# Attention kernel: slots of four heads by two token pairs become slots of four heads by four token pairs

## Chip, cores and metric

The kernel runs on one core of one Trainium2 chip. The metric is device time in microseconds, the median of several executions. Engines are named as in the profile: PE (TensorE matmul), PEld (its weight loads), ACT (ScalarE), DVE (VectorE), POOL (GpSimd) and SP (the queue that issues the DMAs).

## What is computed

The input is 64 sequences of 64 tokens with 256 features and a context of the same shape. First comes a small channel attention (called z below). Then one transformer layer follows with two cross-attentions over the same context and a GELU MLP:

```python
def _cross_attention(q_in, kv_in, wq, bq, wk, bk, wv, bv, wo, bo, bias_k, bias_v):   # 16 heads of 128
    qh = (q_in @ wq + bq).reshape(b, q_len, H, K)
    kh = (kv_in @ wk + bk).reshape(b, t, H, K)
    vh = (kv_in @ wv + bv).reshape(b, t, H, K)
    kh = jnp.concatenate([kh, jnp.broadcast_to(bias_k, (b, 1, H, K))], axis=1)     # a 65th key
    vh = jnp.concatenate([vh, jnp.broadcast_to(bias_v, (b, 1, H, K))], axis=1)
    logits = jnp.einsum("bqhk,bthk->bhqt", qh, kh) / scale
    weights = jax.nn.softmax(logits, axis=-1)
    ctx = jnp.einsum("bhqt,bthk->bqhk", weights, vh).reshape(b, q_len, H * K)
    return ctx @ wo + bo
x = x + _cross_attention(_layer_norm(x, ...), xf_1, ...)       # first attention
x = x + _cross_attention(_layer_norm(x, ...), xf_2, ...)       # second attention
h = jax.nn.gelu(_layer_norm(x, ...) @ w_fc1 + b_fc1, approximate=False) @ w_fc2 + b_fc2
return x + h
```

## The kernel before

Each engine has its own hand-written instruction stream, and the streams meet at semaphores. The 4096 tokens form 8 blocks of 512 tokens, that is of 4 pairs of sequences. With two attentions there are 16 block passes, numbered g. A pass has 4 groups of 4 heads, and each group takes two half-slots, one for pairs 0 and 1 and one for pairs 2 and 3. So there are 8 half-slots in a pass and 128 in all, numbered U, with u = U % 8.

In a half-slot PE does, in this order: the logits of the half-slot in two runs of 64 x 64 matmuls (L1243) with the values of the half-slot before (L1259) between them; then six projections for later half-slots (`project`, L1144, six matmuls of 512 columns each: weights and activations are each split into a high and a low part and three products are summed); then the output product of the half-slot before (L1275, 24 matmuls of 256 columns). After a pass `finish` (L1285) adds the share of the bias value. Projections are named Q, K, V (queries, keys, values of one head or one pair), F (first MLP product), W and R (small transforms of bias rows and parameters).

The product of a projection waits in a PSUM bank until ACT has copied it out (`evac`). `bank_plan` writes two banks, `ps_pr`, in turn; `ps_c`, two other banks, belongs to the values. ACT copies each context product into `cx_hi` in a rounded form (L735), DVE takes the rest into `cx_lo` (L963), and the output product needs both. The softmax is a chain on DVE and ACT: maximum (L974), difference (L978), exponential (L747), sum, scale, two transposes (L992, L993), and four DMAs that bring the turned blocks to `pt_sb`.

Beside this loop lie pieces that are done once in a pass or only when the weights change. `ln_stats`, `rstd_of` (on POOL) and `ln_normalise` prepare the next pass's input on DVE at u = 2 and u = 3; the result is turned by DMA, and at u = 5 ACT scales and rounds it (`x_high`: h_raw L698, h_hi L701) and DVE takes the rest (`x_low`: h_lo L877). `SPLITS` says after which slot a quarter of a weight matrix is split: ACT rounds it (L638) and POOL takes the rest (L552, `w_lo`). The 65th key lies as a 65th column in `k_sb` and is written by POOL (`bias_columns`, L543).

After slot 127 the MLP follows: eight blocks of `m_fc1` (48 matmuls) and `m_fc2` (96 matmuls, L1321).

Of the kernel before, what the change touches and what calls it, by code (L numbers as in the profile page):

```python
# [59 lines left out]

RAW = 4
FIRST_TILES = (0, 1, 4, 5, 2, 3, 6, 7)
BIAS_ROWS = {0: 0, 1: 1, 2: 2, 4: 3, 61: 4, 63: 5, 65: 6, 67: 7}
# [42 lines left out]

# [1268 lines left out]
```

## Time and profile before

| | |
|---|---|
| median of 3 runs | 2082.89 us (2080.8 to 2087.56) |
| profiled execution, its own time | 2086.33 us |
| its span | 2084.7 us |
| PE busy | 2046.9 us, 98% |
| PEld busy | 1775.4 us, 85% |
| DVE busy | 1111.9 us, 53% |
| ACT busy | 1055.3 us, 51% |
| POOL busy | 307.4 us, 15% |
| mean granted TensorE clock | 0.997 of full speed |

The profile is that of one execution, 1.6 us of which lie outside the span. The z stage takes the first 191 us, the 128 half-slots run from there to about 1910 us, and the MLP fills the rest. Busy time of a matmul is modelled: neighbouring matmuls overlap in the rows, so the distance from one start to the next tells what a matmul costs.

### The profile page before, as it was taken

How to read it: one execution, taken by the hardware profiler on the slowest of the kernel's cores; microseconds unless marked ns; L12 is line 12 of the kernel's file. 1: busy time of each engine (PE TensorE's matmuls, PEld its weight loads, DVE VectorE, ACT ScalarE, POOL GpSimd, SP SyncE). 2: the span in 40 equal slices, each digit the busy share in tenths (PEclk: the TensorE clock that was granted, in tenths of full speed). 3: DMA queues.
4: the chain of work that ended last, by engine and by line, in shares of the span. 5: the costliest groups of instructions: out<-in, count | busy, mean ns of one | idle time of the engine just before them, and what ended most of it. 6: DMA issues, size and time to landing. Idle time of an engine off the chain costs nothing.

```text
span 2084.7 us, 61754 instructions
## 1 busy us (share of the span) xinstructions
PE 2046.9 (98%) x27403; PEld 1775.4 (85%) x27403; DVE 1111.9 (53%) x2134; ACT 1055.3 (51%) x1861; POOL 307.4 (15%) x275
## 2 busy tenths in 40 slices
PE   8988999999999999999999999999999999998999
PEld 5776888888888888888888888888888888887998
DVE  6895755454545454544555444444454545455564
ACT  6886454444444444445554444444444444444654
POOL 6882310000000000001320000000000000111121
PEclk9999999999999999999999999999999999999999
DMA  4532111111111111113421111111111111223432
GB/s 142 185 85 65 24 41 41 43 42 43 42 44 42 42 41 36 43 43 104 121 64 42 44 42 43 42 44 42 42 42 44 42 44 42 55 55 89 135 107 71
DMA packets 317683, 125.01 MB, mean 60 GB/s; under 512 B 253004, under 2 KB 302570, under 8 KB 317418
## 3 DMA queue, kind: packets, MB, share of 16 engines
q1 hardware_dynamic: 317418, 121.07, 22.3%
q8 instruction: 216, 3.54, 0.7%
q14 instruction: 49, 0.40, 0.1%
HBM read 73.83 MB, written 29.36 MB: 49 GB/s over the span
## 4 chain that ended last, share of the span: by engine, by line
PE 92%; DVE 3%; POOL 3%; issue 1%; ACT 1%; DMA 0%; SPq 0%; DVEq 0%; ACTq 0%; POOLq 0%
PE ps_pr L1144 55%; PE ps_o L1275 17%; PE ps_l L1243 7%; PE ps_c L1259 6%; PE ps_o L1321 4%; POOL z_xn L529 1%; PE ps_l L1101 1%; POOL z_sn L530 1%; DVE z_nmx L817 1%; PE ps_o L1136 1%; PE ps_pr L1091 1%; POOL z_rs L525 0%; DVE s_sb L989 0%; PE ps_o L1285 0%; DVE z_p L823 0%
## 5 line engine op out<-in xcount | busy, mean ns | idle before, releaser
L974 DVE TENSOR_REDUCE small<-ps_l 128x8 f32<-128x520 f32 x128 | 89.6, 700 | 593.4 <-PE ps_l L1243 593.4
L735 ACT ACTIVATE cx_hi<-ps_c 128x512 fp32r<-128x512 f32 x254 | 137.9, 595 | 404.7 <-PE ps_c L1259 404.7
L1275 PE MATMUL ps_o<-w_hi_o,cx_hi 128*128 128x256 f32 x1016 | 286.4, 282 | 4.8 <-DVE cx_lo L963 4.8
L1275 PE MATMUL ps_o<-w_lo_o,cx_hi 128*128 128x256 f32 x1016 | 285.5, 281 | 0.0
L1275 PE MATMUL ps_o<-w_hi_o,cx_lo 128*128 128x256 f32 x1016 | 285.0, 280 | 0.0
L658 ACT ACTIVATE k_sb<-ps_pr,prm 128x512 f32<-128x512 f32 x256 | 176.3, 689 | 172.6 <-PE ps_pr L1144 172.6
L1144 PE MATMUL ps_pr<-h_hi,w_hi_q 128*128 128x512 f32 x640 | 257.6, 403 | 2.7 <-DVE h_lo L877 1.2
L1144 PE MATMUL ps_pr<-h_hi,w_lo_q 128*128 128x512 f32 x640 | 250.1, 391 | 0.0
L654 ACT ACTIVATE q_sb<-ps_pr,prm 128x512 f32<-128x512 f32 x256 | 176.5, 690 | 143.9 <-PE ps_pr L1144 140.6
L1144 PE MATMUL ps_pr<-h_lo,w_hi_q 128*128 128x512 f32 x640 | 249.1, 389 | 0.0
L662 ACT ACTIVATE v_sb<-ps_pr 128x512 f32<-128x512 f32 x256 | 153.2, 598 | 175.7 <-PE ps_pr L1144 175.7
L1144 PE MATMUL ps_pr<-w_hi_v,c_hi 128*128 128x512 f32 x512 | 207.0, 404 | 0.0
L1275 PEld LDWEIGHTS ps_o<-w_hi_o,cx_hi 128*128 128x128 f32 x1016 | 192.1, 189 | 13.3 <-issue 4.8
L1144 PE MATMUL ps_pr<-w_hi_v,c_lo 128*128 128x512 f32 x512 | 200.1, 391 | 0.0
L1144 PE MATMUL ps_pr<-w_lo_v,c_hi 128*128 128x512 f32 x512 | 199.4, 389 | 0.0
L1144 PE MATMUL ps_pr<-c_hi,w_hi_k 128*128 128x512 f32 x512 | 199.3, 389 | 0.0
L1144 PE MATMUL ps_pr<-c_hi,w_lo_k 128*128 128x512 f32 x512 | 199.3, 389 | 0.0
L1144 PE MATMUL ps_pr<-c_lo,w_hi_k 128*128 128x512 f32 x512 | 199.2, 389 | 0.0
L1275 PEld LDWEIGHTS ps_o<-w_lo_o,cx_hi 128*128 128x128 f32 x1016 | 192.5, 189 | 4.7
L1275 PEld LDWEIGHTS ps_o<-w_hi_o,cx_lo 128*128 128x128 f32 x1016 | 192.3, 189 | 0.0
L1243 PE MATMUL ps_l<-k_sb,q_sb 64*64 64x65 f32 x8192 | 172.0, 221 | 0.9 <-issue 0.8
L983 DVE TENSOR_REDUCE small<-s_sb 128x8 f32<-128x520 f32 x128 | 89.0, 695 | 150.7 <-ACT s_sb L747 150.7
(155 smaller groups left out, 3828.2 us busy)
## 6 DMA issues: line engine op xcount, KB each, us to landing
x_st<-x_scratch SPq DMA_DIRECT2D x41, 512.0 KB, 3.8
pt_sb<-s_sb SPq DMA_DIRECT2D x512, 32.0 KB, 2.0
x_turned<-x_st SPq DMA_DIRECT2D x68, 128.0 KB
x_t<-x_turned SPq DMA_DIRECT2D x17, 512.0 KB, 3.7
ct_st<-ctx_t SPq DMA_DIRECT2D x16, 512.0 KB, 4.7
x_scratch<-x_st SPq DMA_DIRECT2D x16, 512.0 KB, 3.0
w_raw_q<-weights SPq DMA_DIRECT2D x12, 512.0 KB, 5.4
z_x<-x SPq DMA_DIRECT2D x32, 128.0 KB, 2.3
```

The source lines that it names most:

```text
L529: e.tensor_scalar(z_xn[:], z_x[:, i % ZX, :], z_mv[:, par, 0, 0:1], z_rs[:, par, 0:1], ALU.subtract, ALU.mult).then_inc(S.z_norm_x, 1)
L654: e.activation(q_sb[:, place(idx), :], ps_pr[bank][:], ACT.Identity, bias=parameter(0, layer)[:, head:head + 1]).then_inc(S.q_ev, 1)
L658: e.activation(k_sb[:, idx % HG, :, 0:Q], ps_pr[bank][:].rearrange("p (a c) -> p a c", c=Q), ACT.Identity, bias=parameter(1, layer)[:, hea ...
L662: e.activation(v_sb[:, idx % PAIRS, :], ps_pr[bank][:], ACT.Copy).then_inc(S.v_ev, 1)
L735: e.activation(by_batch(context(U)[0], b), ps_c[b][:].rearrange("p (s q) -> p s q", q=Q), ACT.Copy).then_inc(S.cxhi_done, 1)
L974: e.reduce_max(four(mx), logits, AX.X).then_inc(S.max_done, 1)
L983: e.reduce_sum(sm, s_sb[:], AX.X).then_inc(S.sum_done, 1)
L1144: ins = e.matmul(dst, a, b, start=(n == 0), stop=(n == len(terms) - 1))
L1243: ins = e.matmul(ps_l[64 * b:64 * b + 64, i, KEYS * j:KEYS * j + KEYS], q_sb[rows, place(HG * n + j), t:t + Q], k_sb[rows, j, 2 * (p0 + i) ...
L1259: ins = e.matmul(ps_c[b][64 * c:64 * c + 64, o:o + Q], v_sb[r, p0 + i, k:k + 64], pt_sb[r, HG * i + hh, :], start=True, stop=True, skip_gr ...
L1275: ins = e.matmul(ps_o[ph][:, D * i:D * i + D], a[:, i, P * hh:P * hh + P], b[:, hg, D * hh:D * hh + D], start=(hg == 0 and i == 0 and hh = ...
L1321: ins = e.matmul(ps_o[p // 2][:, D * (p % 2):D * (p % 2) + D], g[:, j, t], w, start=(p % 2 == 0 and j == 0 and n == 0), stop=(j == FT - 1 ...
```

## The change

A slot now covers all four pairs of a head group, so `STEPS` is 4 and there are 64 slots; u = U % 4. In a slot PE does: values of the previous slot for pairs 0 and 1, logits, values for pairs 2 and 3, logits, four V projections, output of pairs 0 and 1, four Q projections, output of pairs 2 and 3, four K projections (then W or R, and `finish` at u = 0).

The bias key is no longer a 65th column: it is subtracted from the key bias when the parameters are loaded (one DVE operation behind R), which shifts all logits of a query by the same amount, and the 65th logit becomes zero. DVE therefore takes the maximum with zero and writes the negated maximum as the 65th entry. `bias_columns` on POOL goes.

The four banks `ps_pr` and `ps_c` form one ring, `ps`, for context products (C in the plan) and projections alike. Each use waits for the copy-out of the use four places earlier: the first V projection waits for `cx_lo` of the first context product. There are two context buffers, and the MLP uses the ring of four too. DVE does `cx_lo` at the start of a slot instead of behind the softmax. The layer norm's three pieces lie at u = 1, `x_high` and `x_low` at u = 2, behind all else in the slot. `SPLITS` has the same weights in half as many slots.

```diff
-STEPS = 2 * GROUPS
+STEPS = GROUPS
...
-BIAS_ROWS = {0: 0, 1: 1, 2: 2, 4: 3, 61: 4, 63: 5, 65: 6, 67: 7}
-PARAMETERS = {59: 1, 123: 2}
+
+
+BIAS_ROWS = {0: 0, 1: 1, 2: 2, 3: 3, 30: 4, 31: 5, 32: 6, 33: 7}
+PARAMETERS = {29: 1, 61: 2}
+PROLOGUE = [("Q", n) for n in range(HG)] + [("K", n) for n in range(HG)]
+
+
+def values_of(U, half):
...
+    return [("C", 4 * U + 2 * half + b) for b in range(2)]
...
 def projections(U):
-    n, ph = U // 2, U % 2
-    at = HG * n + HG
-    if U < LAST - 2:
-        uses = ([("V", HG * n + p) for p in range(PAIRS)] + [("Q", at), ("Q", at + 1)] if ph == 0
...
-    elif U == LAST - 2:
-        uses = [("V", HG * n + p) for p in range(PAIRS)] + [("F", 0), ("F", 1)]
+    uses = [("V", HG * U + p) for p in range(PAIRS)]
+    if U < LAST - 1:
+        uses = uses + [("Q", HG * U + HG + h) for h in range(HG)] + [("K", HG * U + HG + h) for h in range(HG)]
     else:
-        uses = [("F", j) for j in range(2, 6)]
+        uses = uses + [("F", j) for j in range(4)]
     if U in BIAS_ROWS:
         uses = uses + [("W", BIAS_ROWS[U])]
     if U in PARAMETERS:
         uses = uses + [("R", PARAMETERS[U])]
-    if U == LAST - 1:
-        uses = uses + [("F", 6), ("F", 7)]
     return uses
...
 def bank_plan():
 
-    seq = list(PROLOGUE)
-    for U in range(LAST):
-        seq += projections(U)
-    return {use: (n % 2, seq[n - 2] if n > 1 else None) for n, use in enumerate(seq)}
+
+    plan, held = {}, {}
+
+    def add(use, bank):
+        plan[use] = bank, held.get(bank)
+        held[bank] = use
+
+    for n, use in enumerate(PROLOGUE):
+        add(use, n % 2)
+    n = 2
+    for U in range(LAST + 1):
+        uses = values_of(U - 1, 0) + values_of(U - 1, 1) if U > 0 else []
+        uses = uses + (projections(U) if U < LAST else [("F", j) for j in range(4, FT)])
+        for use in uses:
+            add(use, n % 4)
+            n += 1
+    return plan
...
-SPLITS = {0: [("v", 1), ("o", 0)], 1: [("k", 2)], 2: [("q", 3), ("v", 2), ("o", 1)], 3: [("k", 3), ("o", 2)], 4: [("v", 3)], 5: [("o", 3)],
-          57: [("q", 0)], 58: [("k", 0), ("v", 0)], 59: [("q", 1)], 60: [("k", 1), ("v", 1)], 61: [("q", 2)],
-          62: [("k", 2), ("v", 2), ("o", 0)], 63: [("q", 3)], 64: [("k", 3), ("v", 3), ("o", 1)], 66: [("o", 2)], 68: [("o", 3)],
-          121: [("q", 0)], 123: [("q", 1)], 125: [("q", 2)], 127: [("q", 3)]}
-
+SPLITS = {0: [("v", 1), ("k", 2), ("o", 0)], 1: [("q", 3), ("v", 2), ("k", 3), ("o", 1)], 2: [("v", 3), ("o", 2)], 3: [("o", 3)],
+          28: [("q", 0), ("k", 0)], 29: [("v", 0), ("q", 1), ("k", 1)], 30: [("v", 1), ("q", 2), ("k", 2)],
+          31: [("q", 3), ("k", 3), ("v", 2), ("o", 0)], 32: [("v", 3), ("o", 1)], 33: [("o", 2)], 34: [("o", 3)],
+          60: [("q", 0)], 61: [("q", 1)], 62: [("q", 2)], 63: [("q", 3)]}
...
+            def context_high_of(U, half, b):
+                e.wait_ge(S.pv_done, 2 * U + (half + 1))
+                ge(e, S.o_done, 2 * U + half - 1)
+                bank = PLAN[("C", 4 * U + 2 * half + b)][0]
+                e.activation(by_batch(cx_hi[half], b), ps[bank][:].rearrange("p (s q) -> p s q", q=Q), ACT.Copy).then_inc(S.cxhi_done, 1)
+
+            def contexts_high(U):
+                for half in range(2):
+                    for b in range(2):
+                        context_high_of(U, half, b)
...
             def super_slot(U):
                 g, u = U // STEPS, U % STEPS
                 uses = projections(U)
                 if U >= 1:
-                    context_high_of(U - 1, 0)
-                    context_high_of(U - 1, 1)
-
-                if U < LAST - 1:
-                    evac(uses[0])
+                    contexts_high(U - 1)
+
+                evac(uses[0])
+                evac(uses[1])
                 e.wait_ge(S.sub_done, U + 1)
                 e.activation(s_sb[:], s_sb[:], ACT.Exp, scale=SCALE).then_inc(S.exp_done, 1)
+                evac(uses[2])
+                evac(uses[3])
+                if u == 3 and g + 1 < ALL:
+                    context_high(g + 1)
+                if u == 0 and g > 0:
+                    bias_high(g - 1)
                 if U < LAST - 1:
-                    for n, use in enumerate(uses[1:]):
+                    for use in uses[4:]:
                         evac(use)
...
-                if u == 5:
+                if u == 2:
                     x_high(g + 1)
-                if u == 6 and g + 1 < ALL:
-                    context_high(g + 1)
                 for n, group in SPLITS.get(U, []):
                     split_high(n, group, stage_of(U))
 
             for U in range(LAST):
                 super_slot(U)
...
+                    ins = e.tensor_copy(prm[:, idx % 2, :], (ps[bank][:, 0:PRM] if idx else ps_o[1][:, 256:256 + PRM]))
+                    if idx == LAYERS:
+                        ins.then_inc(S.prm_ok, 1)
+                    else:
+                        ins.then_inc(S.prm_raw, 1)
+                        e.wait_ge(S.prm_raw, idx + 1)
+
+                        e.tensor_tensor(parameter(1, idx), parameter(1, idx), parameter(2, idx), ALU.subtract).then_inc(S.prm_ok, 1)
...
+            def contexts_low(U):
+                for half in range(2):
+                    for b in range(2):
+                        e.wait_ge(S.cxhi_done, 4 * U + 2 * half + (b + 1))
+                        bank = PLAN[("C", 4 * U + 2 * half + b)][0]
+                        hi, lo = by_batch(cx_hi[half], b), by_batch(cx_lo[half], b)
+                        e.tensor_tensor(lo, ps[bank][:].rearrange("p (s q) -> p s q", q=Q), hi.bitcast(F32), ALU.subtract).then_inc(S.cxlo_done, 1)
...
             def super_slot(U):
                 g, u = U // STEPS, U % STEPS
-                hg, ph = u // 2, u % 2
+                if u == 1 and g > 0:
+                    x_out(g - 1)
+                if U >= 1:
+                    contexts_low(U - 1)
+
                 e.wait_ge(S.qk_done, U + 1)
-                e.reduce_max(four(mx), logits, AX.X).then_inc(S.max_done, 1)
+                e.reduce_max(mx, logits, AX.X).then_inc(S.max_done, 1)
                 e.wait_ge(S.max_done, U + 1)
+                e.tensor_scalar(mx, mx, 0.0, None, ALU.max).then_inc(S.mxz_done, 1)
+                e.wait_ge(S.mxz_done, U + 1)
                 if U > 0:
                     e.wait_ge(pt_ld[(U - 1) % 2], ((U - 1) // 2 + 1) * 64)
-                e.tensor_tensor(s_sb[:].rearrange("p (a h) c -> p a h c", a=2), logits,
-                                four(mx).unsqueeze(3).to_broadcast([P, 2, HG, KEYS]), ALU.subtract).then_inc(S.sub_done, 1)
-                if u == 1 and g > 0:
-                    x_out(g - 1)
+                e.tensor_scalar(s_sb[:, :, Q], mx, -1.0, None, ALU.mult)
+                e.tensor_tensor(s_sb[:, :, 0:Q], logits, mx.unsqueeze(2).to_broadcast([P, PAIRS * HG, Q]), ALU.subtract).then_inc(S.sub_done, 1)
...
+                ge(e, S.pv_done, 2 * U)
                 e.transpose(pt_sb[:], s_sb[:, :, 0:Q])
                 e.transpose(s_sb[:, :, 0:Q], s_sb[:, :, 0:Q]).then_inc(S.turned, 1)
...
-                if U >= 1:
-                    context_low_of(U - 1)
                 if u == 0 and g > 0:
                     bias_low(g - 1)
                 for use in projections(U):
-                    if use[0] != "F":
+                    if use[0] in "WR":
                         evac(use)
+                if u == 1:
+                    ln_stats(g + 1)
+                    ln_normalise(g + 1)
+                if g + 1 == ALL and u == 2:
+                    m_stats(1)
+                    m_normalise(1)
                 if u == 2:
-                    ln_stats(g + 1)
-                if u == 3:
-                    ln_normalise(g + 1)
-                if g + 1 == ALL and u == 4:
-                    m_stats(1)
-                if g + 1 == ALL and u == 5:
-                    m_normalise(1)
-                if u == 5:
                     x_low(g + 1)
...
 
 
-                n, p0 = U // 2, 2 * (U % 2)
                 if half == 0:
-                    e.wait_ge(S.q_ev, HG * n + HG)
-                    e.wait_ge(S.k_ev, HG * n + HG)
-                    e.wait_ge(S.bias_col, n + 1)
+                    e.wait_ge(S.q_ev, HG * U + HG)
+                    e.wait_ge(S.k_ev, HG * U + HG)
...
+                for x in range(2):
+                    for j in range(HG):
+                        for b in range(2):
+                            for r in range(2):
+                                i = r ^ half
+                                rows, pair, o = slice(64 * r, 64 * r + 64), 2 * i + x, Q * (HG * x + j)
+                                t = P * pair + Q * b
+                                ins = e.matmul(ps_l[64 * b:64 * b + 64, i, o:o + Q], q_sb[rows, j, t:t + Q], k_sb[rows, j, 2 * pair + b, :],
+                                               start=(half == 0 and x == 0 and j == 0), stop=(half == 1), skip_group_check=True)
                 ins.then_inc(S.qk_done if half else S.half_done, 1)
...
+            def values(U, half):
+
                 e.wait_ge(pt_ld[U % 2], (U // 2 + 1) * 64)
-                e.wait_ge(S.v_ev, PAIRS * n + (p0 + 2))
-                ge(e, S.cxlo_done, 2 * U)
+                e.wait_ge(S.v_ev, PAIRS * U + PAIRS)
+                banks = [PLAN[use][0] for use in values_of(U, half)]
+                for use in values_of(U, half):
+                    if PLAN[use][1] is not None:
+                        e.wait_ge(*evac_of(PLAN[use][1]))
...
-            for U in range(LAST - 1):
+            for U in range(LAST):
+                if U > 0:
+                    values(U - 1, 0)
                 logits(U, 0)
                 if U > 0:
-                    values(U - 1)
+                    values(U - 1, 1)
                 logits(U, 1)
-                for use in projections(U):
+                uses = projections(U)
+                for use in uses[0:4]:
                     project(use)
-                if U >= 1:
-                    output(U - 1)
+                if U > 0:
+                    output(U - 1, 0)
+                for use in uses[4:8]:
+                    project(use)
+                if U > 0:
+                    output(U - 1, 1)
+                for use in uses[8:]:
+                    project(use)
                 if U % STEPS == 0 and U > 0:
                     finish(U // STEPS - 1)
...
+            values(LAST - 1, 0)
+            values(LAST - 1, 1)
+            for j in range(4, 6):
+                project(("F", j))
+            output(LAST - 1, 0)
+            output(LAST - 1, 1)
             finish(ALL - 1)
+            for j in range(6, FT):
+                project(("F", j))
...
-                        e.wait_ge(S.m_gelu, b * FT + (j - 1))
-                        m_fc1(b, j, (j + M_BANK) % 2)
+                        e.wait_ge(S.m_gelu, b * FT + j - 3)
+                        m_fc1(b, j, (j + M_BANK) % 4)
```

Three places of the program orders. The first is ACT where `x_high` of a pass stands, in the kernel before (half-slots u = 5 and 6) and then in the changed one (slots u = 2 and 3).

```order
L747 ACTIVATE s_sb<-s_sb 128x520
L654 ACTIVATE q_sb<-ps_pr,prm 128x512
L658 ACTIVATE k_sb<-ps_pr,prm 128x8x64 x4
L698 ACTIVATE h_raw<-x_t,prm 128x512 x2
L701 ACTIVATE h_hi<-h_raw 128x1024
L735 ACTIVATE cx_hi<-ps_c 128x8x64 x2
L662 ACTIVATE v_sb<-ps_pr 128x512
```

```order
L623 ACTIVATE q_sb<-ps_pr,prm 128x512 x2
L627 ACTIVATE k_sb<-ps_c,prm 128x512 x2
L627 ACTIVATE k_sb<-ps_pr,prm 128x512 x2
L658 ACTIVATE h_raw<-x_t,prm 128x512 x2
L661 ACTIVATE h_hi<-h_raw 128x1024
L693 ACTIVATE cx_hi<-ps_c 128x8x64 x2
L693 ACTIVATE cx_hi<-ps_pr 128x8x64 x2
L631 ACTIVATE v_sb<-ps_c 128x512 x2
```

In both `x_high` lies between the key copies and the context copies. What moved is on PE, which is the second place: the start of a half-slot before, and the start of a slot after (the row L1158 is a W, which only eight slots have).

```order
L1275 MATMUL ps_o<-w_lo_o,cx_hi 128x256
L1275 MATMUL ps_o<-w_hi_o,cx_lo 128x256
L1243 MATMUL ps_l<-k_sb,q_sb 64x65 x16
L1259 MATMUL ps_c<-pt_sb,v_sb 64x64 x32
L1243 MATMUL ps_l<-k_sb,q_sb 64x65 x16
L1144 MATMUL ps_pr<-h_hi,w_hi_q 128x512
```

```order
L1112 MATMUL ps_c<-c_lo,w_hi_k 128x512
L1112 MATMUL ps_c<-c_hi,w_lo_k 128x512
L1158 MATMUL ps_c<-w_raw_o,lmat 17x256 x4
L1228 MATMUL ps_pr<-pt_sb,v_sb 64x64 x32
L1211 MATMUL ps_l<-k_sb,q_sb 64x64 x32
L1228 MATMUL ps_c<-pt_sb,v_sb 64x64 x32
L1211 MATMUL ps_l<-k_sb,q_sb 64x64 x32
L1112 MATMUL ps_pr<-w_hi_v,c_hi 128x512
```

Before, an output product of 24 matmuls lay between the last key projection and the short matmuls; now the short matmuls follow the key projections at once, and the first V projection, whose bank is that of the first context product, follows the short ones. The third place is DVE around the one-off work R of the second attention's parameters, first before (half-slot 59), then after (from the end of slot 29 into slot 30).

```order
L993 STREAM_TRANSPOSE s_sb<-s_sb 128x8x64
L963 TENSOR_TENSOR cx_lo<-ps_c,cx_hi 128x8x64 x2
L889 COPY prm<-ps_pr 128x84
L893 TENSOR_TENSOR lmat<-prm 128x16
L895 COPY lmat<-prm 128x16
L846 TENSOR_SCALAR x_st<-x_st,mv,rstd 128x256 x4
L850 STREAM_TRANSPOSE x_st<-x_st 128x1024
L974 TENSOR_REDUCE small<-ps_l 128x8
```

```order
L963 STREAM_TRANSPOSE s_sb<-s_sb 128x16x64
L846 COPY prm<-ps_c 128x84
L853 TENSOR_TENSOR prm<-prm 128x16
L857 TENSOR_TENSOR lmat<-prm 128x16
L859 COPY lmat<-prm 128x16
L793 BN_STATS st_52<-x_st 128x6 x4
L797 BN_AGGR mv<-st_52 128x2 x4
L803 TENSOR_SCALAR x_st<-x_st,mv,rstd 128x256 x4
L807 STREAM_TRANSPOSE x_st<-x_st 128x1024
L929 TENSOR_TENSOR cx_lo<-ps_c,cx_hi 128x8x64
```

Before, `cx_lo` came ahead of the R work and the normalising, and the statistics a half-slot earlier; now the R work, the whole layer norm and only then `cx_lo` follow each other. With W in the place of R the same holds in slots 1 and 33.

## Rows read from the trace of the kernel before

**Rows 1.** Chain that ended last, shares of the span by engine (page, part 4).

```profile
PE 92%; DVE 3%; POOL 3%; issue 1%; ACT 1%; DMA 0%; SPq 0%; DVEq 0%; ACTq 0%; POOLq 0%
```

**Rows 2.** Busy us of each engine in one pass: stretch, length, engines, clock, DMA.

```profile
343.45:449.77 106.32, 106.32 (x1509) 93.13 (x1509) 51.89 (x98) 49.19 (x79) 4.59 (x7) 1.00 0.18 42
```

**Rows 3.** The chain in order of time, MLP: start, us, piece.

```profile
1926.50 10.90 PE ps_pr L1144 x48
1937.40 11.20 PE ps_o L1321 x96
```

**Rows 4.** Timeline of PE around the short matmuls: start, us, instruction, [idle before].

```profile
354.58 0.70 PE L1243 MATMUL ps_l<-k_sb,q_sb 64*64 64x65 f32 x32
355.10 1.11 PE L1259 MATMUL ps_c<-pt_sb,v_sb 64*64 64x64 f32 x64
356.03 0.65 PE L1243 MATMUL ps_l<-k_sb,q_sb 64*64 64x65 f32 x32
356.61 0.50 PE L1144 MATMUL ps_pr<-w_hi_v,c_hi 128*128 128x512 f32 x1
```

**Rows 5.** Timeline, last key projection and `x_high` of the last pass.

```profile
1871.17 0.39 PE L1144 MATMUL ps_pr<-c_hi,w_lo_k 128*128 128x512 f32 x1
...
1871.60 0.69 ACT L658 ACTIVATE k_sb<-ps_pr,prm 128x512 f32<-128x512 f32 x1 [0.67 <-PE ps_pr L1144]
...
1872.19 1.51 ACT L698 ACTIVATE h_raw<-x_t,prm 128x512 f32<-128x512 f32 x2
...
1873.73 1.06 ACT L701 ACTIVATE h_hi<-h_raw 128x1024 fp32r<-128x1024 f32 x1
...
1874.69 1.04 ACT L638 ACTIVATE w_hi_q<-w_raw_q 128x1024 fp32r<-128x1024 f32 x1
...
1874.82 1.23 DVE L877 TENSOR_TENSOR h_lo<-h_raw,h_hi 128x1024 fp32r<-128x1024 f32 x1 [1.95 <-ACT h_hi L701]
```

**Rows 6.** Values and context copies: two rows of the timeline, one group by line.

```profile
1006.37 1.11 PE L1259 MATMUL ps_c<-pt_sb,v_sb 64*64 64x64 f32 x64
...
1007.55 1.08 ACT L735 ACTIVATE cx_hi<-ps_c 128x512 fp32r<-128x512 f32 x2 [1.81 <-PE ps_c L1259]
...
L963 DVE TENSOR_TENSOR cx_lo<-ps_c,cx_hi 128x512 fp32r<-128x512 f32 x254 | 158.8, 663 | 0.0
```

**Rows 7.** Timeline, W and the layer norm's statistics in the first pass.

```profile
227.86 1.78 DVE L903 TENSOR_TENSOR bw_f<-ps_pr,bw_f 17x256 f32<-17x256 f32 x4 [1.98 <-PE ps_pr L1190]
229.56 1.39 DVE L836 BATCH_NORM_STATS2 st<-x_st 128x6 f32<-128x256 f32 x4
...
231.78 1.03 POOL L536 TENSOR_TENSOR rstd<-rstd,mhalf 128x4 f32<-128x4 f32 x1
```

**Rows 8.** Timeline of DVE and of POOL, layer norm beside weight splits, first pass.

```profile
242.87 5.64 DVE L846 TENSOR_SCALAR x_st<-x_st,mv,rstd 128x256 f32<-128x256 f32 x4
248.54 1.25 DVE L850 STREAM_TRANSPOSE x_st<-x_st 128x1024 f32<-128x1024 f32 x1
...
242.95 2.38 POOL L552 TENSOR_TENSOR w_lo_k<-w_raw_k,w_hi_k 128x1024 fp32r<-128x1024 f32 x1 [2.42 <-ACT w_hi_k L638]
245.29 2.42 POOL L552 TENSOR_TENSOR w_lo_o<-w_raw_o,w_hi_o 128x1024 fp32r<-128x1024 f32 x1
```

**Rows 9.** What PE waited for, whole span: us in total, times, longest.

```profile
PE ps_o L1275 <- DVE cx_lo L963: 4.8, 3, 2.1
...
PE ps_o L1321 <- issue: 3.3, 1, 3.3
...
PE ps_c L1259 <- DMA pt_sb<-s_sb: 1.0, 1, 1.0
```

**Rows 10.** Two waits on PE's timeline, and a stretch behind the second: busy, clock.

```profile
169.37 1.09 PE L1101 MATMUL ps_l<-z_mm,z_mn 64*64 64x256 f32 x16 [1.49 <-ACT z_p L607]
...
243.09 0.35 PE L1275 MATMUL ps_o<-w_hi_o,cx_hi 128*128 128x256 f32 x1 [1.89 <-DVE cx_lo L963]
...
244.00:248.00 4.00, 4.00 (x47) 0.57 0.10 17
```

More of the change, by code:

```diff
@@ L149, in build @@
     prm, _ = sp.put("prm", [P, 2, PRM])
-    small, _ = sp.put("small", [P, 3, 2 * HG])
+    small, _ = sp.put("small", [P, 3, PAIRS * HG])
     mx, sm, rc = small[:, 0, :], small[:, 1, :], small[:, 2, :]
@@ L189, in build @@
     cx_at = sp.at + W_OFF + OFF
-    cx_hi, _ = sp.put("cx_hi", [P, 2, HG * P], F32R, cx_at)
-    cx_lo, _ = sp.put("cx_lo", [P, 2, HG * P], F32R, cx_at + PART)
-    sp.at = cx_at + 2 * PART
-    k_sb, _ = sp.put("k_sb", [P, HG, 2 * PAIRS, KEYS])
-    s_sb, _ = sp.put("s_sb", [P, 2 * HG, KEYS])
+    cx_hi = [sp.put("cx_hi", [P, 2, HG * P], F32R, cx_at + 2 * PART * half)[0] for half in range(2)]
+    cx_lo = [sp.put("cx_lo", [P, 2, HG * P], F32R, cx_at + 2 * PART * half + PART)[0] for half in range(2)]
+    sp.at = cx_at + 4 * PART
+    k_sb, _ = sp.put("k_sb", [P, HG, 2 * PAIRS, Q])
+    s_sb, _ = sp.put("s_sb", [P, PAIRS * HG, KEYS])
     pbt_sb, _ = sp.put("pbt_sb", [P, TOK], F32R)
@@ L238, in build @@
     b2_bc, _ = sp.put("b2_bc", [P, D], F32, w_at["v"] + 10240)
-    last_hi, _ = sp.put("last_hi", [P, 2, HG * P], F32R, w_at["v"] + 16384 + W_OFF + OFF)
-    last_lo, _ = sp.put("last_lo", [P, 2, HG * P], F32R, w_at["v"] + 20480 + W_OFF + OFF)
-    def context(U):
-        return (last_hi, last_lo) if U == LAST - 1 else (cx_hi, cx_lo)
     def by_batch(t, b):
@@ L653, in evac @@
                         e.wait_ge(S.z_vmm, ZPAIRS)
[L654 removed]
+                    e.activation(q_sb[:, idx % HG, :], ps[bank][:], ACT.Identity,
                                  bias=parameter(0, layer)[:, head:head + 1]).then_inc(S.q_ev, 1)
@@ L1194, in m_fc1 @@
             def m_fc1(b, j, bank):
-                three(ps_pr[bank][:], [(cols("q", c, j), (h_hi[:, c, :], h_lo[:, c, :])) for c in range(DC)]).then_inc(S.m_fc1, 1)
+                three(ps[bank][:], [(cols("q", c, j), (h_hi[:, c, :], h_lo[:, c, :])) for c in range(DC)]).then_inc(S.m_fc1, 1)
             z_project(0)
@@ L1257, in values, with output @@
                             for b in range(2):
-                                r, o, k = slice(64 * b, 64 * b + 64), Q * (HG * i + hh), K * hh + 64 * c
-                                ins = e.matmul(ps_c[b][64 * c:64 * c + 64, o:o + Q], v_sb[r, p0 + i, k:k + 64], pt_sb[r, HG * i + hh, :],
+                                r, o, k, pair = slice(64 * b, 64 * b + 64), Q * (HG * i + hh), K * hh + 64 * c, 2 * half + i
+                                ins = e.matmul(ps[banks[b]][64 * c:64 * c + 64, o:o + Q], v_sb[r, pair, k:k + 64], pt_sb[r, HG * pair + hh, :],
                                                start=True, stop=True, skip_group_check=True)
                 ins.then_inc(S.pv_done, 1)
-            def output(U):
+            def output(U, half):
                 g, u = U // STEPS, U % STEPS
-                hg, ph = u // 2, u % 2
-                if g % BLOCKS == 0 and ph == 0:
-                    e.wait_ge(S.wo_ok, g // BLOCKS * GROUPS + (hg + 1))
+                if g % BLOCKS == 0 and half == 0:
+                    e.wait_ge(S.wo_ok, g // BLOCKS * GROUPS + (u + 1))
                 if u == 0:
                     ge(e, S.xout_done, g)
-                e.wait_ge(S.cxlo_done, 2 * U + 2)
-                hi, lo = context(U)
+                e.wait_ge(S.cxlo_done, 4 * U + 2 * half + 2)
+                hi, lo = cx_hi[half], cx_lo[half]
                 for i in range(2):
@@ L1274, in output @@
                         for n, (a, b) in enumerate(((hi, w_hi["o"]), (hi, w_lo["o"]), (lo, w_hi["o"]))):
-                            ins = e.matmul(ps_o[ph][:, D * i:D * i + D], a[:, i, P * hh:P * hh + P], b[:, hg, D * hh:D * hh + D],
-                                           start=(hg == 0 and i == 0 and hh == 0 and n == 0), stop=False, skip_group_check=True)
+                            ins = e.matmul(ps_o[half][:, D * i:D * i + D], a[:, i, P * hh:P * hh + P], b[:, u, D * hh:D * hh + D],
+                                           start=(u == 0 and i == 0 and hh == 0 and n == 0), stop=False, skip_group_check=True)
                 ins.then_inc(S.o_done, 1)
@@ L1339, in _ @@
                     for p in range(2):
-                        m_fc2(b, p, tiles(b)[first:end])
+                        m_fc2(b, p, range(first, end))
                 for p in range(2, PAIRS):
```

173 lines of the change are left out of this document (49 added, 124 removed).

## Prediction

> **What bounds the kernel now.** I read the chain of work that ended last first: 92% of it is PE [rows 1]. Then I took one whole pass of the attention by stretches: PE is busy 106.32 of 106.32 us at the full clock, while DVE and ACT are busy only 51.89 and 49.19 us [rows 2]. So in the steady state nothing but PE counts, and there are two questions: does the change shorten PE's own work, and does it make PE wait where now it doesn't?
>
> PE's own work is read from distances between starts. In the chain, 48 matmuls of 512 columns take 10.90 us, 0.227 each, and 96 of 256 columns take 11.20, 0.117 each [rows 3]. Between 355.10 and 356.03 lie the 64 value instructions, 0.93 us or 14.5 ns each; the logits have as many per half-slot [rows 4]. A half-slot is 106.32/8 = 13.29 us, less an eighth of `finish` (4 x 0.117): 13.23. Its parts at these rates are 36 x 0.227 + 24 x 0.117 + 128 x 0.0145 = 8.17 + 2.81 + 1.86 = 12.84. So 0.39 us of a half-slot is spent on getting into and out of the short matmuls: they start late, and the last ones run empty before the wide ones begin.
>
> Last, PE's waits: 4.8 + 3.3 + 1.0 = 9.1 us in five waits, all in the first pass or at the end [rows 9], and what the clock does behind them. After a wait of 1.89 us at 243.09 the granted clock fell to 1.2 GHz: over the 4 us from 244 its mean is 0.57, so 0.43 x 4 = 1.7 us are lost besides. After a wait of 1.49 us at 169.37 it did not fall [rows 10].
>
> **What the change removes.** One entry into the short matmuls instead of two in the same work: 64 x 0.39 = **25 us** gained. Bounds: nothing, if the cost grows with the length of the run; not more, since the other 64 entries stay. I take 25, since the short rate in the middle of a run shows no such cost. The 65th column gives no sum of its own: 64 columns more or less than 65 is 1/65 of 8192 x 14.5 ns, under 2 us, and values of 64 columns cost no less than logits of 65 [rows 4]. `bias_columns` on POOL and half of DVE's and ACT's fixed costs go; neither engine is waited for in the steady state, so nothing is gained.
>
> The waits of the first pass and the end should go: at the end the values of the last slot come after four MLP products and an output, and two more MLP products lie behind `finish`, so the last residual hides behind them. I remove 9.1 us and three falls of the clock, 9.1 + 3 x 1.7 = **14 us**, and put back 0.6 us at the end for the first context product.
>
> **What it adds: a wait of the first V projection.** In the new ring its bank is held by the first context product, until `cx_lo` of that is done. Put t = 0 at the first short matmul of a slot; the last key projection started about 0.3 us earlier. The four short runs take 4 x 0.93 + 0.2, so V could start at t = 3.9. In a plain slot the first values are seen by ACT 1.18 us after their start (1006.37 to 1007.55), one copy takes 0.6, `cx_lo` 0.66 [rows 6], with the hand-overs done at 2.6: no wait. The logits need the last key copy: it starts 0.43 us after that matmul and takes 0.69 [rows 5], so it ends at 0.8, and the values cover it until 0.93. That is tight; a hand-over 0.1 us longer would cost 64 x 0.1 = 6 us.
>
> In the slot behind `x_high` it is different. Before, the output product (2.8 us) lay between the last key projection and the short matmuls; it covered `x_high`. Now it doesn't. By the last pass [rows 5]: key copy at t = 0.12, h_raw 0.59 later (1871.60 to 1872.19), h_hi 1.54 later at 2.25, h_lo on DVE 1.09 later at 3.34, 1.23 long, to 4.55. DVE does `cx_lo` only then, 0.66, and with 0.1 for the hand-over V starts at 5.3: a wait of 1.4 us. This happens once a pass. Weight splits lengthen it, for ACT's 1.04 us each come ahead of the context copies too.
> - 12 slots with `x_high` alone: 12 x 1.4 = 16.8.
> - `x_high` and 1, 1, 2 or 3 splits (slots behind 62, 34, 2 and 30; the last two have a W, which gives 0.6 back): ACT is free at 3.2 + 1.0 each, and 1.4 later V can start: 1.7 + 1.7 + 2.2 + 3.1 = 8.7.
> - 3 or 4 splits alone (behind 0 and 31): 0.6 + 1.6 = 2.2.
>
> **What it adds: the layer norm in front of `cx_lo`.** Normally the layer norm (u = 1) runs in the second half of its slot, when DVE is idle. But DVE's stream has W or R ahead of it, and these come from PE at the very end of the slot. So in slots 1, 29, 33 and 61 statistics, normalising and transpose move into the next slot, in front of `cx_lo`. From the first statistic to rstd are 231.78 + 1.03 - 229.56 = 3.25 us, W takes 1.78 [rows 7], the transpose 1.25 [rows 8]. In all four the program order also has weight splits on POOL right behind rstd, and normalising beside splits is slow: four operations took 5.64 us, from 242.87, while POOL ran two splits of 2.4 us from 242.95 to 247.71 [rows 8]; one operation goes through with each split, the rest in 0.35 each. So normalising beside n splits takes 2.38n + 0.35(4 - n). With W or R at 1.9, 1.0, 2.9 and 0.35 (small copies estimated at 0.2 to 0.3 each), 3.25, that, and 2.05 for transpose, `cx_lo` and hand-over:
> - behind 1 (4 splits): 1.9 + 3.25 + 9.5 + 2.05 = 16.7, wait 12.8
> - behind 29 (3): 1.0 + 3.25 + 7.5 + 2.05 = 13.8, wait 9.9
> - behind 33 (1): 2.9 + 3.25 + 3.4 + 2.05 = 11.6, wait 7.7
> - behind 61 (1): 0.35 + 3.25 + 3.4 + 2.05 = 9.05, wait 5.2
>
> Sum 35.6. Bounds: nothing for POOL's part gives 6.0 (the V weights of that slot are themselves the second split) + 3.9 + 5.7 + 3.2 = 18.8.
>
> Beside that row stands the Trainium skill, "SBUF — State Buffer", section "Who interferes with whom": VectorE and GpSimd share a port pair as an exclusive lock, and whoever issues first holds it for the whole instruction. By it the four normalising operations would go first if they issue first, one split less is waited for in each of the four slots, and the sum would be 4 x 2.4 - 4 x 0.35 = 8 us shorter. The row shows DVE starting 0.08 us earlier and held all the same.
>
> The long waits also cost clock, as at 243.09: I count six (these four and those of 2.2 and 3.1), 6 x 1.7 = **10 us**. Waits of 1.4 to 1.7 I count without a fall, by the 1.49 of [rows 10].
>
> **Sum.** Waits 16.8 + 8.7 + 2.2 + 35.6 + 0.6 = 64; clock 10; gained 25 and 14: +35 us. The profiled execution took 2086.3 us (span 2084.7 and 1.6 around it), so it would become 2121. It stood 3.4 us over the median of the runs, so I put the median at 2082.9 + 35 = **2118 us**, 1.7% slower.
>
> **Rivals.**
> - *POOL doesn't hold DVE, or DVE's operations go first*: 35.6 becomes 18.8, or 27.6 with one split less in each of the four slots; the time 2101 to 2110. For it: POOL's spans are rough, and nothing shows which of the two comes first behind rstd. Against: two operations of one row held one after the other.
> - *The clock falls behind the short waits too.* 14 waits of 1.4 to 1.7 us, each 1.7 more: +24, 2142. For it: 1.89 was enough. Against: 1.49 was not.
> - *The entry cost grows with the run, so the 25 us are not gained*: the change doesn't do what it says; 2143. Against: the start of a run is late only once.
> - *Faster: aligned keys of 64 columns make each logits instruction cheaper.* It has to give back 35 us over 8192 instructions, 4.3 of 14.5 ns, to break even; at half the cost, 59 us, the time is 2059. Against: the values are 64 wide and contiguous now, and take the full 14.5 ns.
> - *No change*: V's wait is covered by something I don't see, the gain pays for the rest: 2080 to 2088.
>
> **Chances.** About 6 us (0.3%) is what a measurement here can tell from no change. My forecast has 0.57, the held DVE not holding 0.12, the clock 0.13, no gain 0.07, other slower outcomes 0.02; no change 0.04, faster 0.05. The range 2095 to 2146 takes in the first four. Faster by over 0.3%: 0.05; within: 0.04; slower: 0.91.
>
> **What will show it.** A plain slot of 26.1 us instead of 2 x 13.23; PE's waits for `cx_lo`, 1.4 us once a pass; waits of 5 to 13 us behind slots 1, 29, 33 and 61, with normalising operations of some 2.4 us in the first two; the clock at 0.5 behind those. I am wrong if V waits in plain slots too, if the logits wait for the key copy, or if `x_high` starts before the last key copy.

## The result, and the profile after

The changed kernel takes **2179.6 us** (median of 4 runs, 2177.2 to 2184.5) against 2085.2 of the kernel before on the same chip: ratio 1.0457, 95% interval 1.0428 to 1.0487. It is slower, as forecast, but by 94 us, not by 35, and outside the range of 2095 to 2146.

Three lines of the changed kernel's page (busy time, granted clock in 40 slices, chain by engine):

```profile
PE 2050.4 (94%) x27403; PEld 1776.5 (81%) x27403; DVE 1074.9 (49%) x1752; ACT 1039.8 (48%) x1793; POOL 301.5 (14%) x211
PEclk9999899999999999999899999999999999999999
PE 86%; issue 6%; DVE 4%; POOL 3%; ACT 1%; DMA 0%; SPq 0%; DVEq 0%; POOLq 0%; ACTq 0%
```

PE's share of the chain fell from 92% [rows 1] to 86%. Most of what took its place is "issue", 6% now and 1% before: time in which PE waited for nothing that the profile can name. PE's waits over the whole span (total, times, longest):

```profile
PE ps_l L1211 <- issue: 36.9, 28, 2.7
PE ps_pr L1112 <- DVE cx_lo L929: 17.9, 4, 12.4
PE ps_c L1112 <- DVE cx_lo L929: 17.9, 5, 8.2
PE ps_pr L1228 <- issue: 17.8, 16, 1.6
PE ps_c L1228 <- issue: 8.7, 7, 1.6
```

L1228 are the values, L1211 the logits: 63.4 us of nameless waits inside the short matmuls. The kernel before has a single one there, ahead of its first logits:

```profile
PE ps_l L1243 <- issue: 0.8, 1, 0.8
```

Beside them stand the forecast waits for `cx_lo`, 35.8 us. Two neighbouring plain slots, without and with a nameless wait (stretch, length, busy time, clock):

```profile
446.69:472.89 26.20, 26.20 (x377) 22.98 (x376) 15.94 (x29) 10.68 (x17) 1.26 (x2) 1.00 0.30 72
472.89:500.56 27.67, 26.44 (x378) 23.09 (x377) 10.36 (x14) 11.04 (x17) 0.00 (x0) 1.00 0.12 31
```

The first is the forecast slot of 26.1 us. The second is what most others are like. PE's timeline at the second one's start:

```profile
472.89 1.16 PE L1228 MATMUL ps_c<-pt_sb,v_sb 64*64 64x64 f32 x64
473.88 1.11 PE L1211 MATMUL ps_l<-k_sb,q_sb 64*64 64x64 f32 x64
474.81 0.53 PE L1228 MATMUL ps_pr<-pt_sb,v_sb 64*64 64x64 f32 x21
476.57 0.85 PE L1228 MATMUL ps_pr<-pt_sb,v_sb 64*64 64x64 f32 x42 [1.23 <-issue]
```

PE stops after the 21st of 64 value matmuls. No semaphore is waited for there: the program has its waits ahead of the first of them. So by the program neither bank, key copy nor probabilities can be late. I numbered all of TensorE's instructions: a weight load and a matmul for each that the timeline counts, and the instructions that only wait. 55 of the 63 slots with four short runs have such a stop (in slots 4, 5, 6 and 50 it falls on the first V projection, right behind the burst), and it ends each time at an instruction whose number is 192 to 195 above a multiple of 256. In the program the place wanders: values in slots 10 to 21, logits in 22 to 49, values again from 55.

### The profile page after: what moved, and what is told of

It is laid out like the page before. It is cut to its first block, busy times and chain, and to the rows that moved or that the text cites. A ratio compares the mean times of both kernels' runs of the same rounds, so it can differ in the third digit from the quotient of the medians.

```text
span 2182.9 us, 60738 instructions
## 1 busy us (share of the span) xinstructions
PE 2050.4 (94%) x27403; PEld 1776.5 (81%) x27403; DVE 1074.9 (49%) x1752; ACT 1039.8 (48%) x1793; POOL 301.5 (14%) x211
## 4 chain that ended last, share of the span: by engine, by line
PE 86%; issue 6%; DVE 4%; POOL 3%; ACT 1%; DMA 0%; SPq 0%; DVEq 0%; POOLq 0%; ACTq 0%
PE ps_c L1112 26%; PE ps_pr L1112 26%; PE ps_o L1243 16%; PE ps_l L1211 5%; PE ps_o L1295 4%; PE ps_c L1228 3%; PE ps_pr L1228 2%; POOL z_xn L509 1%; POOL z_sn L510 1%; PE ps_l L1069 1%; DVE x_st L803 1%; DVE z_nmx L774 1%; PE ps_o L1104 1%; PE ps_pr L1059 0%; POOL z_rs L505 0%
## 5 line engine op out<-in xcount | busy, mean ns | idle before, releaser
L627 ACT ACTIVATE k_sb<-ps_c,prm 128x512 f32<-128x512 f32 x126 | 86.8, 689 | 245.8 <-PE ps_c L1112 245.8
L623 ACT ACTIVATE q_sb<-ps_c,prm 128x512 f32<-128x512 f32 x126 | 87.0, 690 | 219.1 <-PE ps_c L1112 219.1
L1211 PE MATMUL ps_l<-k_sb,q_sb 64*64 64x64 f32 x8192 | 153.3, 219 | 37.8 <-issue 36.9
L1211 PEld LDWEIGHTS ps_l<-k_sb,q_sb 64*64 64x64 f32 x8192 | 138.7, 135 | 42.2 <-issue 42.0
L623 ACT ACTIVATE q_sb<-ps_pr,prm 128x512 f32<-128x512 f32 x130 | 89.7, 690 | 96.8 <-PE ps_pr L1112 96.8
L1228 PE MATMUL ps_pr<-pt_sb,v_sb 64*64 64x64 f32 x4096 | 116.0, 221 | 17.9 <-issue 17.8
L1112 PE MATMUL ps_pr<-h_hi,w_hi_q 128*128 128x512 f32 x324 | 126.7, 391 | 1.7 <-DVE h_lo L834 1.2
L1112 PE MATMUL ps_c<-w_hi_v,c_hi 128*128 128x512 f32 x256 | 109.2, 426 | 18.3 <-DVE cx_lo L929 17.9
L1112 PE MATMUL ps_pr<-h_lo,w_hi_q 128*128 128x512 f32 x324 | 126.3, 390 | 0.0
L1112 PE MATMUL ps_pr<-h_hi,w_lo_q 128*128 128x512 f32 x324 | 126.2, 390 | 0.0
```

The lines of the kernel that those rows point to most:

```text
L623: e.activation(q_sb[:, idx % HG, :], ps[bank][:], ACT.Identity, bias=parameter(0, layer)[:, head:head + 1]).then_inc(S.q_ev, 1)
L627: e.activation(k_sb[:, idx % HG, :, :], ps[bank][:].rearrange("p (a c) -> p a c", c=Q), ACT.Identity, bias=parameter(1, layer)[:, head:hea ...
L1112: ins = e.matmul(dst, a, b, start=(n == 0), stop=(n == len(terms) - 1))
L1211: ins = e.matmul(ps_l[64 * b:64 * b + 64, i, o:o + Q], q_sb[rows, j, t:t + Q], k_sb[rows, j, 2 * pair + b, :], start=(half == 0 and x == 0 ...
L1228: ins = e.matmul(ps[banks[b]][64 * c:64 * c + 64, o:o + Q], v_sb[r, pair, k:k + 64], pt_sb[r, HG * pair + hh, :], start=True, stop=True, s ...
```

## The experiments

**Theory A**: the stop is TensorE's instruction supply. The page of either kernel has one queue of instructions with 216 transfers of 16 KB in the span:

```profile
q8 instruction: 216, 3.54, 0.7%
```

55,410 TensorE instructions over 216 transfers are about 256 each. A plain slot of 757 to 767 instructions is three such blocks, and its four runs of short matmuls, 512 instructions in 4 us, are two of them. **Rival B**: a semaphore's wait inside the slot that the profile doesn't name. The forecast's own terms (norm, input) are tested beside them.

**The place of the blocks.** Only instructions that wait for something long done are added, in slots 9 to 29 and 40 to 62, so that there the blocks keep the place that they have in slots 8 and 9 (`PAD` mostly holds 9, 11, 9 and 1 by turns; two waits make one instruction):

```
-for use in uses[4:8]:
+for n, use in enumerate(uses[4:8]):
+    for _ in range(2 * ((PAD.get(U, 0) + n) // 4)):
+        e.wait_ge(S.ident_ok, 1)
     project(use)
```

> The changed kernel with 320 more TensorE instructions, each only a wait for a semaphore that was raised at the start: 9, 11, 9 and 1 of them ahead of the query projections of slots 9 to 29 and 40 to 62, so that every one of these slots is exactly 768 instructions (three blocks of 256, 16 KB) long. The order of the work, its banks and its waits are those of the changed kernel. Theory A (the stall inside the short matmuls is TensorE's instruction supply: one block of 16 KB lands, the next is asked for only as a block is entered, and 512 instructions in 4 us outrun it; where a border between blocks falls in the burst decides, and slots 8 and 9 of the changed kernel, whose burst starts 158 instructions behind a multiple of 256 by the profile's count, have no stall): these 45 slots keep the place of slots 8 and 9 and lose their stall, 52 us in the sum of the profile's gaps, less up to 12 us that come out where the ScalarE pass over the next input had been hidden under a stall; 2128 to 2142 us. Rival B (the stall is a wait of the second values for a bank, the keys' copy or the probabilities): instructions that only wait for something done change nothing, 2178 to 2186 us.

Measured 2133.0 us (2126.9 to 2135.2), 1.0238 of the kernel before (1.0210 to 1.0265): 47 us come from 320 more instructions, and rival B falls. A plain slot, and one behind an input's pass (stretches, as above):

```profile
474.74:500.90 26.16, 26.16 (x378) 22.89 (x377) 10.36 (x14) 11.04 (x17) 0.00 (x0) 1.00 0.14 32
500.90:528.31 27.41, 26.18 (x377) 22.88 (x376) 11.59 (x16) 14.12 (x21) 3.19 (x1) 1.00 0.21 52
```

PE's timeline where the burst of the second ends:

```profile
503.75 1.13 PE L1212 MATMUL ps_l<-k_sb,q_sb 64*64 64x64 f32 x64
506.10 0.50 PE L1113 MATMUL ps_c<-w_hi_v,c_hi 128*128 128x512 f32 x1 [1.23 <-DVE cx_lo L930]
```

The slots behind padded ones take 26.1 to 26.9 us, but for those behind 29 and 61 and every fourth one, in which the wait behind `x_high` now stands bare: about 1.2 us, which I forecast at 1.4. In the changed kernel the supply's stop hid it in all but two plain slots (7 and 51).

**Two bursts.** The first two V projections go between the first values and logits and the second (TensorE's part of the edit; the order of the copies and of the four banks follows it):

```
 logits(U, 0)
+for use in uses[0:2]:
+    project(use)
 if U > 0:
     values(U - 1, 1)
 logits(U, 1)
-for use in uses[0:4]:
+for use in uses[2:4]:
     project(use)
```

> The changed kernel with the first two value projections between the first values and logits (256 instructions) and the second values and logits (256 instructions); ScalarE and VectorE evacuate in that order and the rotation of the four banks follows it. Theory A (instruction supply): no stretch of short matmuls holds a whole block of 256 instructions any more, so nearly all of the 67 us of stalls without a releaser go; back come a second entry into the short matmuls in each slot (63 x 0.2 to 0.4 = 13 to 25 us) and up to 14 us of the input's ScalarE pass that the stall had covered: 2125 to 2150 us. Rival B (a semaphore's wait inside the slot): the same waits stand in the same order, the second entry is added, 2190 to 2206 us.

Measured 2147.9 us (2146.5 to 2150.9), 1.0314 (1.0296 to 1.0332): theory A. Of the nameless stops four are left, 4.6 us. One slot, from second burst to second burst:

```profile
348.20:374.69 26.49, 26.49 (x377) 22.88 (x376) 14.66 (x27) 11.15 (x17) 1.27 (x2) 1.00 0.24 52
```

26.49 us with two entries against 26.16 with one: an entry costs 0.33 us, not 0.39, and what was gained by joining the half-slots (2 x 13.23 = 26.46 before) is just given back.

**The layer norm first.**

```
+if u == 1:
+    ln_stats(g + 1)
+    ln_normalise(g + 1)
 for use in projections(U):
     if use[0] in "WR":
         evac(use)
-if u == 1:
-    ln_stats(g + 1)
-    ln_normalise(g + 1)
```

> The changed kernel with one thing moved on VectorE: the layer norm of the next input stands ahead of the copy of the bias weights or parameters, not behind it. Theory A: the four long waits of TensorE for the contexts' low parts, 12.4, 8.2, 6.5 and 3.4 us behind slots 1, 29, 33 and 61, go, with about 2 us of half clock behind each: 38 us less, 2138 to 2146 us; the stalls inside the short matmuls stay as they are. Rival: the norm is late because its input or the GpSimd engine's power operation is late, and only changes its place: 2165 to 2185 us.

Measured 2144.9 us (2144.1 to 2147.7), 1.0300 (1.0283 to 1.0317): 34.7 us less. Waits for `cx_lo` go from 35.8 to 5.1 us (3.5 for `ps_c`, as below, and 1.6 for `ps_pr`), and the supply's stops stay (61.4 us):

```profile
PE ps_l L1211 <- issue: 38.2, 28, 2.4
PE ps_pr L1228 <- issue: 15.5, 15, 1.6
PE ps_c L1228 <- issue: 7.7, 8, 1.4
...
PE ps_c L1112 <- DVE cx_lo L929: 3.5, 4, 1.2
```

**The supply by itself.** 1024 short matmuls, each with its weight load, behind the last one of the changed kernel, without a wait.

```
+for x in range(32):
+    for j in range(HG):
+        for b in range(2):
+            for r in range(2):
+                rows, o = slice(64 * r, 64 * r + 64), Q * (HG * (x % 2) + j)
+                e.matmul(ps_l[64 * b:64 * b + 64, r, o:o + Q], ident[rows, 0:Q], ident[rows, 0:Q], start=True, stop=True, skip_group_check=True)
```

> The changed kernel with 1024 short matmuls of the same shape (64 x 64, f32, with their weight loads: 2048 instructions) behind TensorE's last one, without any wait and into a bank that is no longer read; the output does not depend on them. Theory A (instruction supply): the first one or two blocks of 256 instructions run at the 14.7 ns a matmul of the kernel's bursts, each later block of 128 matmuls takes 3.3 to 3.8 us, the least distance of two fetches in the trace; 24 to 29 us for all, with six or seven gaps of 1.3 to 1.8 us at equal distances of 256 instructions. Rival B (there is no limit of supply): 15 us without a gap.

A single execution: 2204.1 us. PE's timeline:

```profile
2175.20 2.68 PE L1322 MATMUL ps_l<-ident 64*64 64x64 f32 x168
2178.85 2.10 PE L1322 MATMUL ps_l<-ident 64*64 64x64 f32 x128 [0.96 <-issue]
2182.32 2.09 PE L1322 MATMUL ps_l<-ident 64*64 64x64 f32 x128 [1.38 <-issue]
2186.06 2.09 PE L1322 MATMUL ps_l<-ident 64*64 64x64 f32 x128 [1.65 <-issue]
2189.81 2.09 PE L1322 MATMUL ps_l<-ident 64*64 64x64 f32 x128 [1.65 <-issue]
2193.28 2.09 PE L1322 MATMUL ps_l<-ident 64*64 64x64 f32 x128 [1.38 <-issue]
2197.03 2.09 PE L1322 MATMUL ps_l<-ident 64*64 64x64 f32 x128 [1.65 <-issue]
2200.49 1.51 PE L1322 MATMUL ps_l<-ident 64*64 64x64 f32 x88 [1.38 <-issue]
```

The queue of instructions from 2174 us to the end, eight transfers for 2048 instructions:

```profile
q8 instruction: 8, 0.13, 1.8%
```

Every 128 matmuls, that is 256 instructions, PE stops; a block takes 3.46 to 3.75 us from start to start, 2.1 of it work. All take 26.8 us where the pace inside a block would give 15. This is the disputed cost bare. The start times of the transfers show the turn that theory A names: each time PE goes on 2.2 to 2.7 us after a transfer has begun, and the next transfer begins only 1.1 to 1.6 us after that.

**All three together**: the padding, the norm first, and `x_high` taken from the end of the slot to ScalarE's pause behind the last query copy (its transfer is issued ahead of the probabilities').

```
-for use in uses[4:]:
+for n, use in enumerate(uses[4:]):
     evac(use)
-if u == 2:
-    x_high(g + 1)
+    if u == 2 and n == 3:
+        x_high(g + 1)
```

> The padded kernel (slots 9 to 29 and 40 to 62 of exactly 768 instructions) with the layer norm ahead of the bias weights' copy, and with ScalarE's pass over the next input taken from the end of its slot into the 3.5 us in which ScalarE waits between the query and the key copies (its transfer is issued ahead of the probabilities'). Theory A (three separate costs that add): 2133 less 35 (the norm, as measured alone) less 16 (13 waits of 1.23 us, in each slot behind an input's pass, which the padded kernel shows bare): 2076 to 2088 us, that is what the kernel before takes or a little less. Rival C (the waits cover one another, so that each fix alone showed the whole of a shared cost): 2095 to 2115 us.

Measured 2079.0 us (2075.9 to 2085.1, 12 runs) against 2083.4 of the kernel before on that chip, 0.9980 (0.9968 to 0.9991): the costs add. With these three the changed kernel is 0.2% below the kernel before; the interval ends just short of 1, and 4 us are less than the 6 that I had called the least that can be told from no change. PE is busy 98% of the span, the clock stays at 2.4 GHz through the attention, and of waits for `cx_lo` 3.7 us are left. Two lines of its page:

```profile
PE 2025.5 (98%) x27403; PEld 1759.5 (85%) x27403; DVE 1068.4 (52%) x1752; ACT 1045.2 (50%) x1793; POOL 296.6 (14%) x211
PEclk9999999999999999999999999999999999999999
```

**The same with two bursts in place of the padding** (the edits of the second, third and fifth experiment).

> The kernel with the short matmuls in two bursts of 256 instructions, with the layer norm first and the input's pass moved as in the padded one. Theory A: 2148 less 35 (norm) less 13 (15 waits of 0.85 us that the split kernel shows in the slots behind an input's pass); the second entry into the short matmuls stays, 63 x 0.36 us = 23 us by the slot of 4.97 + 21.52 = 26.49 us against 26.13: 2095 to 2106 us. Rival C: 2110 to 2125 us.

Measured 2095.8 us (2093.4 to 2096.8), 1.0060 (1.0042 to 1.0079). It fits that the second entry separates it from the padded one: 63 x 0.33 = 21 us, against the 17 us that lie between the two. What else differs between them was not taken apart.

**More padding**, 236 and 213 instructions in slots 2 and 33, spread over their projections, and weight splits in ScalarE's pause too.

```
 for n, (a, b) in enumerate(terms):
+    for _ in range(min(pad[0], pad[1])):
+        e.wait_ge(S.ident_ok, 1)
+        e.wait_ge(S.ident_ok, 1)
+        pad[0] -= 1
...
-for n, group in SPLITS.get(U, []):
+for n, group in rest:
```

> The padded kernel with norm and input's pass moved, and more: 236 and 213 further waiting instructions spread over the projections of slots 2 and 33, so that slots 3 to 8 and 34 to 39 start their burst at the stall-free place too, and two of the weight splits of a slot made between the query and key copies, not all at the slot's end. Theory A: less again by the stalls of slots 5, 6 and 34 to 37 (2.3, 0.3, 1.7, 1.7, 1.2 and 1.6 us) and by the waits behind the splits (2.1, 0.8, 2.0, 0.7, 0.8 us), 15 us at most, less what 449 waiting instructions cost where TensorE can't run past them: 2062 to 2078 us, below the kernel before. Rival: the waiting instructions take TensorE's time, some 50 ns each by their own rows: 2085 to 2100 us.

Measured 2082.0 us (2078.6 to 2084.1), 0.9991 (0.9982 to 1.0001): no gain, and above what theory A gave, so this expectation missed. Of the slots that it aimed at, 5 to 8 and 35 to 39 take 26.1 to 26.6 us, but 3, 4 and 34 still stop (0.67, 0.45 and 0.25 us), and the two with the long padding are slow. Slots 2 and 5 of it:

```profile
238.83:277.04 38.21, 36.80 (x388) 23.12 (x385) 12.03 (x18) 15.28 (x23) 4.69 (x2) 1.00 0.11 31
332.79:358.91 26.12, 26.12 (x377) 22.90 (x377) 15.95 (x29) 10.68 (x17) 1.26 (x2) 1.00 0.31 74
```

Slot 2 took 28.85 us in the version with all three together: 9.4 us more with 236 waiting instructions, 40 ns each on average; slot 33, with 213, takes 34.56 against 28.90, 27 ns each, of which a fall of the clock in it has a share. Nine in a slot cost nothing that can be seen (26.16).

## Why the prediction was wrong

The direction held, and so, nearly, did the layer norm's term; the sum missed by 60 us, in the main because of one step. None of the three signs came by which I would have known that I was wrong.

**The step that failed** is the first of what the change removes: 25 us "since the short rate in the middle of a run shows no such cost". The 14.5 ns of [rows 4] hold over 256 instructions in a row; I carried them over to 512, and so put TensorE's instruction supply at nothing. The trace of before could have warned: 256 instructions to a transfer, no burst in it longer than that, and no two of its transfers less than 3.33 us apart, while its bursts of 256 are eaten in 1.9. Of the gain 64 x 0.30 = 19 us came (a slot without a stop takes 26.16 us against 26.46 for two half-slots, and with `finish` 26.64 against 26.94). Against it stands the supply. I set aside the four slots with a norm's wait (2, 30, 34, 62) and the eight in or near splits, W or R (1, 3, 4, 5, 29, 31, 32, 33). Over the 50 that are left, the time above 26.16 (26.64 where `finish` is in it) sums to 70 us; 2.4 of it are waits behind `x_high`, and a part is a fall of the clock in slot 49. The rival nearest to it, that the entry's cost grows with the run, had 0.07 and the wrong mechanism. I called the logits' key copy tight; it was not late.

The Trainium skill, "Runtime: NRT & Kernel Launch", section "Instruction fetch mechanics", says that an engine's instructions come in blocks of 16 KiB (256), that the next is fetched while the current one runs, and that a crossing is mostly hidden. The trace agrees on the blocks. On the hiding it agrees only where a block lasts: before, nearly all half-slots take 13.22 to 13.23 us (13.71 with `finish`), wherever the border lies, while in the run of 1024 a block eaten in about 2 us leaves 1.0 to 1.7 us bare. I had not weighed it.

**The layer norm** came as forecast, its normalising almost to the digit. DVE's timeline behind slot 1:

```profile
237.32 1.78 DVE L867 TENSOR_TENSOR bw_f<-ps_c,bw_f 17x256 f32<-17x256 f32 x4 [11.39 <-PE ps_c L1158]
...
242.30 9.47 DVE L803 TENSOR_SCALAR x_st<-x_st,mv,rstd 128x256 f32<-128x256 f32 x4 [1.48 <-POOL rstd L516]
251.80 1.25 DVE L807 STREAM_TRANSPOSE x_st<-x_st 128x1024 f32<-128x1024 f32 x1
```

The first of POOL's four splits beside it:

```profile
242.23 2.34 POOL L524 TENSOR_TENSOR w_lo_q<-w_raw_q,w_hi_q 128x1024 fp32r<-128x1024 f32 x1
```

Normalising beside 4, 3, 1 and 1 splits took 9.47, 7.45, 3.39 and 3.41 us; I had 9.5, 7.5, 3.4, 3.4. With the norm first it takes 1.38, beside no split. PE's waits were 12.4, 8.2, 6.5 and 3.4 (30.6), I had 12.8, 9.9, 7.7 and 5.2 (35.6): in the last three, a supply stop of 0.8 to 1.2 us in the same burst covered a part. Of the rule on the shared port that I weighed (the Trainium skill, "SBUF — State Buffer", section "Who interferes with whom"), the case was the other way round: POOL's split started some 0.06 us ahead in all four, and DVE was held, as the rule has it; the rival had counted on DVE issuing first.

**The clock.** Six falls were forecast, 10 us. There were eight in the attention, with some 70 of the projections' matmuls at 0.43 us (1.2 GHz) instead of 0.227: 70 x 0.2 = 14 us. Five of the six came (not the one behind slot 2); the other three follow supply stops, of 1.9, 2.0 and 2.5 us. So the four slots behind the norm cost 45 us together, of which 30.6 are the waits; the norm moved alone gave 35 back.

**`x_high` and the splits.** Where the wait behind `x_high` shows it is 1.23 us for 1.4, but it shows in two plain slots, 2.4 us, where the sum had 16.8 for twelve: the supply's stop lay over it, and by that luck the miss is some 14 us smaller. In the eight slots in or near splits, W or R the time above a plain slot is 22.5 us. It holds stops (those of slots 5 and 29 with a fall of the clock), waits behind splits and the added matmuls; I did not take these apart.

**The sum**: -19 + 70 + 45 + 22.5 = 118 us. The spans differ by 98. The 20 us between are a remainder, not measured apart: I put them down to the waits of before and its own slots with splits, where I had 14.

What stays open in part: why eight slots (2, 7 to 9, 51 to 54), and with them the padded ones, escape. What the DMA engines moved (each 109 is one transfer of 16 KB), in 40 slices of 0.15 us, from 419 to 425 us around the start of slot 8's burst (420.03), and from 473 to 479 behind that of slot 10's (472.89):

```profile
GB/s 0 0 109 0 0 0 0 0 0 0 0 0 0 0 0 0 0 0 0 0 0 0 0 0 0 0 0 0 109 0 0 0 0 0 0 0 0 0 0 0
...
GB/s 0 0 0 0 0 0 109 0 0 0 0 0 0 0 0 0 0 0 0 0 0 0 0 0 0 0 0 0 0 0 0 109 0 0 0 0 0 55 0 0
```

In slot 8 a transfer starts at 419.3, 0.7 us ahead of the burst, in slot 10 at 473.9, 1.0 us into it. The place alone does not decide. In the padded kernel the bursts of slots 9, 30 and 62 start 158, 156 and 154 instructions behind a multiple of 256; the transfer starts 0.34 us ahead of the first and 0.62 and 0.60 us into the others, and the first has no stop, the others 0.77 and 0.59 us. Slots 30 and 62 lie behind a slot with R. That fits an instruction stream that runs ahead of the array while wide matmuls last and so asks earlier; no run varied it by itself.

## What to carry to other kernels

Joining two stretches of many tiny matmuls is not free even if every operand is ready: count TensorE's instructions, weight loads included, and see whether a stretch eats a whole block of 256 faster than the next one comes (here 3.5 to 3.75 us). A wait that the profile puts down to "issue" in the middle of a run of equal instructions, at equal distances in the instruction count, was this here. And a short wait can hide under another: the input's pass cost 2.4 us in plain slots until the supply was mended, and then 1.2 us in every fourth one.
